# Cross-attention and mixture of experts on one core: the loads of x are issued in another place of the queue

**Profile.** One profiled execution on the slowest core, in us unless ns is written; L12 is line 12 of the kernel. 1 busy time (PEld: TensorE's weight loads), 2 busy tenths in 40 slices (PEclk: granted clock), 3 DMA queues, 4 the chain that ended last, 5 costly groups with the idle time before them and its releaser, 6 DMA issues.

```text
span 668.1 us, 8743 instructions
## 1 busy us (share of the span) xinstructions
PE 581.3 (87%) x2842; PEld 415.9 (62%) x2842; DVE 354.2 (53%) x670; ACT 282.1 (42%) x421; POOL 224.5 (34%) x175
## 2 busy tenths in 40 slices
PE   1897878878988984159999999999999999999994
PEld 1544444444444543038888888888888888888883
DVE  5777666666667876844333554344543336432312
ACT  2575555555656762224333334333434343334310
POOL 4676666656566732340003033030050030330002
PEclk9999988987989995559999999999999999999998
DMA  4522222222222121342325144333253331542001
GB/s 120 172 66 80 80 80 84 90 86 88 79 93 82 58 103 47 126 126 81 110 86 166 64 160 154 126 110 116 92 200 111 126 126 63 189 158 94 1 1 63
DMA packets 46600, 67.73 MB, mean 101 GB/s; under 512 B 8560, under 2 KB 25072, under 8 KB 46576
## 3 DMA queue, kind: packets, MB, share of 16 engines
q1 hardware_dynamic: 42736, 54.84, 24.6%
q0 software_dynamic: 3840, 12.59, 5.6%
HBM read 54.70 MB, written 12.64 MB: 101 GB/s over the span
## 4 chain that ended last, share of the span: by engine, by line
PE 57%; DVE 4%; issue 3%; POOL 2%; DMA 1%; ACT 0%; POOLq 0%; DVEq 0%; ACTq 0%
PE two L1415 27%; PE four L1445 9%; PE four L1442 9%; PE four L1444 9%; DVE junk L1037 1%; PE four L1258 1%; POOL rnorm L468 1%; PE two L1268 1%; POOL w_lo L524 1%; DMA x_got<-x2n_dram,idx_all 1%; POOL half_sum L501 0%; PE bank_t L1296 0%; PE bank_m L1403 0%; PE bank_t L1403 0%; DVE onehot L1124 0%
## 5 line engine op out<-in xcount | busy, mean ns | idle before, releaser
L750 ACT ACTIVATE h_f<-two 128x512 f32<-128x512 f32 x64 | 38.3, 598 | 230.6 <-PE two L1415 230.6
L1198 DVE TENSOR_TENSOR h_lo<-h_f,h_hi 128x512 fp32r<-128x512 f32 x64 | 44.2, 690 | 125.0 <-ACT h_hi L751 125.0
L1415 PE MATMUL two<-xt_hi,w_hi 128*128 (+1 forms) x256 | 102.8, 402 | 0.7 <-ACT xt_hi L739 0.7
L1415 PE MATMUL two<-xt_hi,w_lo 128*128 (+1 forms) x256 | 101.0, 395 | 0.0
L1445 PE MATMUL four<-w_hi,h_lo 128*128 128x512 f32 x256 | 100.5, 393 | 0.0
L1442 PE MATMUL four<-w_hi,h_hi 128*128 128x512 f32 x256 | 100.5, 392 | 0.0
L1444 PE MATMUL four<-w_lo,h_hi 128*128 128x512 f32 x256 | 100.4, 392 | 0.0
L1415 PE MATMUL two<-xt_lo,w_hi 128*128 (+1 forms) x256 | 100.1, 393 | 0.0
L644 ACT ACTIVATE prob<-four,rnorm 128x512 f32<-128x512 f32 x128 | 77.5, 688 | 31.0 <-DVE half_sum L847 13.6
L468 POOL TENSOR_TENSOR rnorm<-ss_max,power 128x8 f32<-128x8 f32 x32 | 64.6, 2019 | 61.8 <-DVE ss_max L799 61.3
L1168 DVE TENSOR_TENSOR w_lo<-raw,w_hi 128x2048 fp32r<-128x2048 f32 x30 | 68.7, 2291 | 23.3 <-ACT w_hi L677 23.3
(11 more groups left out here) (175 smaller groups left out, 795.3 us busy)
## 6 DMA issues: line engine op xcount, KB each, us to landing
raw<-in_L_ffn_W SPq DMA_DIRECT2D x64, 512.0 KB, 4.1
x_all<-in_x SPq DMA_DIRECT2D x16, 256.0 KB, 2.7
c_sb<-in_ctx SPq DMA_DIRECT2D x16, 256.0 KB, 2.8
out<-x_all SPq DMA_DIRECT2D x16, 256.0 KB, 2.0
x2n_dram<-x2n SPq DMA_DIRECT2D x16, 256.0 KB, 2.0
p_inv<-inv_dram SPq DMA_DIRECT2D x30, 128.0 KB, 2.9
few<-p_sum SPq DMA_DIRECT2D x30, 2.0 KB, 2.2
cst<-in_consts SPq DMA_DIRECT2D x1, 354.5 KB, 4.3
```

What stands on the lines that cost most here:

```text
L750: nc.scalar.activation(h_f[m % 2][:, :], z_ps[m % 2][:, :], ACT.Gelu)
L1198: nc.vector.tensor_tensor(h_lo[m % 2][:, :], h_f[m % 2][:, :], h_hi[m % 2][:, :].bitcast(F32), ALU.subtract).then_inc(h_split, 1)
L1415: return nc.tensor.matmul(z[:, :], w_part[c][:, w], x_k, start=start, stop=stop)
```

**Timings so far.**

| | before |
|---|---|
| time, median of 3 runs | 672.2 us |
| the profiled execution: its own time | 669.95 us |
| the profiled execution: span | 668.1 us |
| mean granted TensorE clock | 0.939 |
| TensorE busy | 581.3 us (87%) |
| VectorE busy | 354.2 us (53%) |
| ScalarE busy | 282.1 us (42%) |
| GpSimd busy | 224.5 us (34%) |

**Task.**

```python
def attention(q, k, v):                  # q = layernorm(x), k = v = ctx, split into 8 heads
    qn, kn = l2norm(qh), l2norm(kh)      # over the 64 channels of a head
    sm = softmax(5.0 * einsum('bhdq,bhdk->bhqk', qn, kn), axis=-1)
    return einsum('bhqk,bhdk->bhdq', sm, vh)

x = x + attention(layernorm(x), ctx, ctx)
logits = layernorm(x).reshape(2048, 512) @ Wg + bg          # 4 experts, best 2 of each token
for i in range(4):                       # each expert takes its 512 best-scored tokens
    y = gelu(tok @ W1[i]) @ W2[i] * p    # 512 -> 2048 -> 512
    out = out.at[sel_idx].add(y)
x = x + out
```

**Patch.**

`load_next(u)` issued x and keys of one unit together. It is split in two. `load_next_x` no longer waits for the normalization of an earlier unit (`xn_done`) but for the last load of x on its own semaphore (`x_in[parity]`), and it is called one unit further ahead. `load_next_c` keeps the waits of before and its place among inverses and stores. Ahead of the loop, x of units (1, 0), (1, 1), (2, 0) and (2, 1) is issued before the first weight chunks.

```diff
-            def load_next(u):
-                n = number(u)
-                sp.wait_ge(xn_done, n - 1)
+            def load_next_x(u):
+                sp.wait_ge(x_in[u[1]], 16 * u[0])
                 load_x(u)
+
+            def load_next_c(u):
+                n = number(u)
                 sp.wait_ge(k_split, n - 1)
                 sp.wait_ge(v_ready, n - 1)
                 load_c(u)
 
-            load_next((1, 0))
-            load_next((1, 1))
+            load_next_x((1, 0))
+            load_next_x((1, 1))
+            load_next_c((1, 0))
+            load_next_c((1, 1))
+            load_next_x((2, 0))
+            load_next_x((2, 1))
             for c in range(RAW_BUFS):
                 load_chunk(0, c)
 
-            load_next((2, 0))
+            load_next_c((2, 0))
             spread_inverse((0, 0))
             end = UNITS // 2 - 1
             with sp.Fori(2, end) as h:
-                load_next((h, 1))
+                load_next_x((h + 1, 0))
+                load_next_c((h, 1))
                 spread_inverse((h - 2, 1))
                 store_unit((h - 2, 0))
-                load_next((h + 1, 0))
+                load_next_x((h + 1, 1))
+                load_next_c((h + 1, 0))
                 spread_inverse((h - 1, 0))
                 store_unit((h - 2, 1))
-            load_next((end, 1))
+            load_next_c((end, 1))
```

More of the change, by code:

```diff
@@ L417, in spread_inverse @@
                                  ).then_inc(inv_in, 16)
-            def load_next(u):
+            def load_next_x(u):
+                sp.wait_ge(x_in[u[1]], 16 * u[0])
+                load_x(u)
+            def load_next_c(u):
                 n = number(u)
-                sp.wait_ge(xn_done, n - 1)
-                load_x(u)
                 sp.wait_ge(k_split, n - 1)
```

**Outcome.** Change in run time: -5.1%.

| | before | after |
|---|---|---|
| time, median of 4 runs each | 671.62 us (670.56 to 672.4) | 636.76 us (636.71 to 638.99) |
| ratio | | 0.949, 95% interval 0.9464 to 0.9516 |
| the profiled execution: time, span | 669.95, 668.1 us | 636.73, 634.9 us |
| mean granted TensorE clock | 0.939 | 0.958 |
| TensorE busy | 581.3 us | 568.5 us |

The account below looks back on a forecast made before the run. Gain bounded by what each engine can use: VectorE 3.65 us per unit, TensorE 2.57. At 2.8 us a unit, 28 us over ten units plus about 1 at the start: 672.2 - 29 = 643 us, range 635 to 654.

Parts of the forecast that it names:

- what would cap it: Attention units: TensorE has only 2.57 us per unit to give before nearly always busy; VectorE could start 3.65 us earlier.
- the gain per unit: Attention units: each 15.7 us unit gets 2.8 us shorter, hence 28 us over ten units.
- All ten waits of VectorE for x: Attention stage, before the statistics: all ten VectorE waits for the load of x, 36.5 us together, vanish.
- waits on TensorE or on the sums: Attention units after the change: VectorE would wait now and then for TensorE's transposes or for the sums to arrive.
- The start: Start of the kernel: loads of x also pass the first weights, gaining about 1 us.
- The way to the other side: Attention units: earlier loads delay keys or sums' small transfers, holding VectorE 4 us per unit; about 676 us; slower 0.03.

**Why the prediction was right, and which term was too small.**

The prediction was 643 us, 29 less than before; the change gave 34.9 us. The cause of the gain was the one forecast, but what would cap it was not, and the gain per unit (the work on 128 rows of x) was put too low. The main cause is that each load of x stood in the queue behind the store of a unit's normalized rows. The queue waits there for VectorE to write those rows, so the load went out only then, and VectorE stood still until x landed: about 3.7 us in every unit. With the load moved from just behind that store to just ahead of it, and nothing else changed, the kernel took 637.6 us instead of 670.8. With only the load's own wait exchanged and its place kept, it took 671.1 us. So the place made the gain, not the wait. A unit is measured from one second normalization (x2n) on VectorE to the next.

- All ten waits of VectorE for x were to vanish. Right: 36.5 us in ten waits between 60 and 230 us before; none after, from 60 us on.
- The unit was to get 2.8 us shorter: VectorE could win 3.65 us, but TensorE, which idled 2.57 us per unit for the normalized x, was to have no more than that to give. The 2.8 was picked between the two. This term was mis-sized, and its reason was wrong. The unit went from 15.70 to 12.38 us, 3.32 us less. The 0.52 us beyond the forecast make 5.2 us in ten units, most of the 5.9 us between the 29 us forecast and the 34.9 measured. The wait for one tile was read as all of TensorE's room. TensorE also had short gaps, and its matmuls ran long because the clock fell: the same 640 matmuls took 114.8 us of busy time at a granted clock of 0.92 and 104.4 us at 1.00, which is more than 1 us per unit. At the higher clock its work is about 11.6 us per unit (104.4 us in nearly nine units), so its room before was about 4.1 us by this estimate, more than VectorE could win. After the change, matmuls left out for 0.7 us of busy time per unit left the unit at 12.38 us, so TensorE was not the limit. Twelve added transposes (1.53 us) made it 12.84 us, so about 1.1 us of its room was still there.
- What took back a part of the 3.7 us was VectorE's own work. From the start of a unit's statistics to the start of x2n it took 11.46 us before and 11.84 after, in the mean of nine units, while the gap from x2n to the statistics shrank from 4.24 to 0.53 us: 3.71 less 0.38 is the 3.3 of the unit. The normalization of x grew from 546 to 961 ns, 0.42 us, because it now falls beside a half sum on GpSimd (the addition of softmax terms). That this is what the 0.38 us are made of is not shown by a time: with the half sum held back, the unit became only 0.14 us shorter, as another VectorE instruction was hit instead. The prediction had instead looked for waits on TensorE or on the sums; no such wait appeared.
- The start was to give about 1 us. The first normalized rows (x2n) came 1.5 us earlier, 55.6 instead of 57.1 us. The size is not firm: with the order of the first loads unchanged they came at 57.4 us in the variant that moved only the loop's loads, but already at 56.4 us in the one that only exchanged the wait. The variant that moved only the loop's loads was 0.8 us slower than the whole change, no more than the runs' spread.
- The way to the other side was that the keys or the small transfers of the sums are delayed, for 676 us. It did not happen: the keys' median time to landing is 2.8 us before and after, and from 60 to 200 us VectorE has no listed wait for either.
- The faster TensorE clock alone gives nothing. In the kernel before, with TensorE's idle time filled by transposes that nobody reads, the granted clock rose from 0.91 to 0.99 and the time was 672.7 us against 670.8. But by estimate the full gain needs it: at the old clock the same matmuls fill 12.76 us per unit (114.8 us in nine units), and the unit is now 12.38 us long. No run here combines the moved loads with the old clock.

The Trainium skill, "TensorE: Matmul & The Clock Gate", section "HAM oscillation — how this bites in real kernels", tells of matmuls that start slow after each wait for a DMA, and counts that as lost time. The trace agrees on the first half (0.92 with waits up to 3.5 us, 1.00 without them). On the second the measurement decides: in the kernel before, the slow matmuls lay off the path that sets the unit's length and cost nothing, as the filled idle time shows.

**What to carry to other kernels.**

In a queue that issues in program order, a load waits for everything that the queue waits for ahead of it. Look for a compute engine whose idle time ends on a load issued just after a store, and put loads with a free target ahead of such stores; passing one store can be enough. When you cap a gain by another engine's idle time, take its work at the clock that it will have, count all its gaps, and check what newly runs beside the engine that is released.

**What the runs showed of the hardware.**

One VectorE instruction is stretched by a GpSimd instruction beside it, by a wait and not by a slower pace. In the kernel after, the half sum on GpSimd ran from 132.42 to 133.69 us; the normalization on VectorE, 0.55 us long when alone, began at 133.12 and ended at 133.98, 0.29 us after GpSimd was done. So it was in all eleven normalizations beside a half sum in that trace (VectorE starts at 58.49 to 181.20 us): they took 0.71 to 1.53 us, but ended 0.27 to 0.29 us after the half sum. They were not started over after it, as the whole instruction takes 0.55 us. The Trainium skill, "SBUF — State Buffer", section "Who interferes with whom", says that a VectorE instruction in a two-port mode and a GpSimd instruction exclude each other for a whole instruction, and that the first to issue wins. The trace agrees that the later one waits for the end of the other; in which mode these VectorE instructions ran, no run here shows. Even a tiny instruction pays: with the half sum held back, the floor of the key sums, 128x8 elements, took 533 ns instead of 172. Not every GpSimd instruction does this: in the kernel after, the same operation on the queries' sums lay wholly beside GpSimd's power function (136.79 us, within 135.53 to 137.61) and took 0.17 us. Moving the half sum by about 2 us only changed which instruction was hit.

TensorE's granted clock was 0.92 in a stretch in which it idled for the normalized x in each unit of 15.7 us, up to 3.5 us at a time. After one such wait of 3.45 us it was 0.57 from 143 to 147 us, mostly the lower level (1.2 GHz), and 1.00 (2.4 GHz) from 147 to 155.6 us. From 60 to 200 us it was 0.91 in the kernel before, and 0.99 in the same kernel with 1.5 us of transposes in each of those gaps.
